# Attention and mixture-of-experts kernel: a new order of the calls of a period on four engines, and six of eight units in two 16-bit parts

### Which function is being tuned?

```
x  : 2 x 1024 x 256      ctx: 2 x 77 x 256      mask: 1 x 1 x 1024 x 77
x = x + attention(layernorm(x), ctx, ctx, mask)     # 16 heads of 16
x = x + moe(layernorm(x))

attention:  q = xn Wq^T + bq;  k = ctx Wk^T + bk;  v = ctx Wv^T + bv
            softmax(q k^T / 4, masked) v, then Wo and bo
moe:        logits = x2 w_router; softmax; top 2 of 8 experts; gates normalised
            slot of a token in its expert = running count; at most 768 per expert
            expert(t) = relu(t w1 + b1) w2 + b2     # 256 -> 1024 -> 256
            y = sum of the two experts' outputs, weighted by the gates
```

### What was edited?

Two things are done at once. First, six units (0, 1, 2, 4, 5, 6) are computed in two 16-bit parts and two (3, 7) in float32, where it was four and four. So `exps` has two activations for two more units, `rest_p` runs six times a period, and `times_v` has 24 16-bit matmuls and 4 float32 ones where it had 16 and 8. Second, the calls of a period stand in another order in all four loops, and a few waits follow them: the wait for bo_ready and three others goes from the end of period 0 to the middle of period 1.

TensorE, the end of period 0 and the start of period 1, before: the last rows of `scores_t` for unit 6, `turn_max`, unit 7 with the four extra waits, and unit 0 of the next tile.

The diff, cut to what the prediction speaks of:

```diff
@@ -86,7 +86,9 @@
-    NS = NG // 2
+    SPLIT = (0, 1, 2, 4, 5, 6)
+    PLAIN = (3, 7)
+    NS, NF = len(SPLIT), len(PLAIN)
...
@@ -529,20 +531,19 @@
             for i in range(NM + 2):
                 n = i - 2
+                if n >= 1:
+                    picks(n - 1)
                 if n >= 0:
                     norm2(n)
                 if i + 3 < NM:
                     norm1(i + 3)
-                if n >= 0 and i < NM:
-                    running(n)
-                if n >= 1:
-                    picks(n - 1)
                 if n == 1:
                     pool.wait_ge(S["zero_done"], 16 * (SLOTS // P // 8))
                 if n >= 1:
                     dispatch(n - 1)
-                if n >= 0 and i >= NM:
+                if n >= 0:
                     running(n)
...
@@ -662,11 +663,12 @@
                 src = ps[0:KV, ST + q % 2, :]
-                if q % 2:
-                    a.activation(pn[:, m % 2, q // 2, :], src, ACT.Exp).then_inc(S["exp_done"], 1)
+                if q in PLAIN:
+                    a.activation(pn[:, m % 2, PLAIN.index(q), :], src, ACT.Exp).then_inc(S["exp_done"], 1)
                     return
-                v_ = NS * m + q // 2
-                a.activation(phi[:, m % 2, q // 2, :], src, ACT.Exp)
+                j = SPLIT.index(q)
+                v_ = NS * m + j
+                a.activation(phi[:, m % 2, j, :], src, ACT.Exp)
                 if v_ >= 2:
                     act.wait_ge(S["lo_ready"], v_ - 1)
                 a.activation(pf[:, v_ % 2, :], src, ACT.Exp).then_inc(S["exp_done"], 1)
...
@@ -1376,57 +1382,55 @@
-                if units:
-                    scores_t(i, 0)
+                if n >= 1 and i < NM:
+                    positions(n - 1)
                 if front:
                     turn_xn(f)
+                if units:
+                    scores_t(i, 0)
...
                 if tail:
                     times_v(w, 0)
-                if units:
-                    scores_t(i, 1)
+                if nxt:
+                    scores(i + 1, 0)
                 if front:
                     project_q(f)
-                if nxt:
-                    scores(i + 1, 0)
-                if units:
-                    scores_t(i, 2)
+                if units:
+                    scores_t(i, 1)
                 if nxt:
                     scores(i + 1, 1)
                 if units:
-                    scores_t(i, 3)
+                    scores_t(i, 2)
                 if tail:
                     times_v(w, 1)
                 if nxt:
                     scores(i + 1, 2)
                 if units:
+                    scores_t(i, 3)
                     scores_t(i, 4)
-                if nxt:
-                    scores(i + 1, 3)
-                if units:
-                    scores_t(i, 5)
                 if slots:
                     turn_x2(n)
-                if units:
-                    scores_t(i, 6)
-                if tail:
-                    turn_o(w)
-                if nxt:
-                    turn_max(i + 1)
-                if i == 0:
+                if i == 1:
                     pe.wait_ge(S["wr_loaded"], 16)
                     pe.wait_ge(S["bo_ready"], 1)
                     pe.wait_ge(S["const_step"], 3)
                     pe.wait_ge(S["wo_copied"], 1)
+                if nxt:
+                    scores(i + 1, 3)
+                if units:
+                    scores_t(i, 5)
+                    scores_t(i, 6)
+                if tail:
+                    turn_o(w)
                 if slots:
-                    if n >= 1 and i < NM:
-                        positions(n - 1)
                     logits(n)
                 if units:
                     scores_t(i, 7)
+                if nxt:
+                    turn_max(i + 1)
                 if tail:
                     project_o(w)
```

136 lines of the change are left out of this document (68 added, 68 removed).

### Where does the old version spend its time?

The page is one execution under the profiler, slowest core; times in us unless marked ns, Lnnn a source line. Parts: engine busy times, 40 slices in busy tenths (PEclk is TensorE's granted clock), DMA queues, the critical chain, the costliest instruction groups (busy, mean ns, idle before and its releaser), DMA issues.

```text
span 554.1 us, 10225 instructions
## 1 busy us (share of the span) xinstructions
PE 474.3 (86%) x3757; PEld 444.1 (80%) x3757; DVE 284.8 (51%) x579; ACT 268.3 (48%) x507; POOL 234.0 (42%) x364
## 2 busy tenths in 40 slices
PE   5474989999898978515999999999999999999990
PEld 4353878787777857415999999999999999999990
DVE  3447274788775633211564563745537455465430
ACT  2225254466363541202866765567755577654520
POOL 4612021434744337473043643636436365363531
PEclk9879598999996865655999999999999999999995
DMA  8838289843273101213033341433414334131110
GB/s 259 199 109 265 78 229 279 218 115 123 88 210 115 49 30 48 68 67 117 1 122 101 129 133 39 159 116 141 130 29 165 114 113 147 27 97 38 48 38 1
DMA packets 51767, 63.07 MB, mean 114 GB/s; under 512 B 7515, under 2 KB 46474, under 8 KB 51598
## 3 DMA queue, kind: packets, MB, share of 16 engines
q1 hardware_dynamic: 36118, 41.10, 25.5%
q0 software_dynamic: 6144, 12.64, 6.9%
q10 hardware_dynamic: 9464, 8.79, 5.8%
HBM read 40.97 MB, written 25.72 MB: 120 GB/s over the span
## 4 chain that ended last, share of the span: by engine, by line
PE 59%; POOL 7%; issue 4%; DVE 3%; ACT 1%; DMA 1%; POOLq 0%; DVEq 0%; SPq 0%
PE ps L1161 16%; PE ps L1159 16%; PE ps L1160 16%; POOL expert_in L526 3%; PE ps L1441 2%; PE ps L1260 2%; PE ps L1285 1%; PE ps L1174 1%; PE ps L1304 1%; ACT rows L687 1%; POOL rstd L420 1%; POOL rows L515 1%; DMA xc<-expert_in 1%; DMA expert_in<-rows,sidx 0%; PE ps L1242 0%
## 5 line engine op out<-in xcount | busy, mean ns | idle before, releaser
L792 ACT ACTIVATE hf<-ps,bcol 128x256 f32<-128x256 f32 x192 | 80.0, 468 | 97.1 <-PE ps L1161 97.0
L1159 PE MATMUL ps<-wh,hh 128*128 128x256 f32 x384 | 109.5, 285 | 0.0
L1159 PE MATMUL ps<-xTh,wh 128*128 128x256 f32 x384 | 108.7, 283 | 0.0
L1161 PE MATMUL ps<-xTh,wl 128*128 128x256 f32 x384 | 108.6, 283 | 0.0
L1160 PE MATMUL ps<-xTl,wh 128*128 128x256 f32 x384 | 108.5, 282 | 0.0
L1161 PE MATMUL ps<-wh,hl 128*128 128x256 f32 x384 | 107.7, 280 | 0.0
L1160 PE MATMUL ps<-wl,hh 128*128 128x256 f32 x384 | 107.7, 280 | 0.0
L1110 DVE TENSOR_TENSOR hl<-hf,hh 128x512 fp32r<-128x512 f32 x96 | 66.6, 694 | 78.1 <-ACT hh L798 73.8
L575 POOL DMA_INDIRECT out<-yb,ctok x48 | 51.9, 1082 | 92.8 <-DVE yb L1125 84.3
L567 POOL DMA_INDIRECT acc<-out,ctok x48 | 69.3, 1444 | 37.4 <-issue 22.9
L1159 PEld LDWEIGHTS ps<-xTh,wh 128*128 128x128 f32 x384 | 73.9, 193 | 0.0
(11 more groups left out here) (163 smaller groups left out, 854.7 us busy)
## 6 DMA issues: line engine op xcount, KB each, us to landing
wraw<-in_L_ffn_w SPq DMA_DIRECT2D x16, 1024.0 KB
expert_in<-zrow ACTq DMA_DIRECT2D x6, 1032.0 KB, 7.6
xc<-expert_in SPq DMA_DIRECT2D x24, 258.0 KB
qs<-q_by_head SPq DMA_DIRECT2D x8, 768.0 KB, 5.9
q_by_head<-qh SPq DMA_DIRECT2D x16, 256.0 KB, 2.7
q_by_head<-ql SPq DMA_DIRECT2D x8, 256.0 KB, 3.8
out<-xs SPq DMA_DIRECT2D x4, 512.0 KB
xs<-in_x ACTq DMA_DIRECT2D x1, 1536.0 KB, 11.7
```

Source lines behind the costliest of these rows:

```text
L792: ins = a.activation(hf[:, i % 2, s * CH:(s + 1) * CH], ps[:, i, s * CH:(s + 1) * CH], ACT.Relu, bias=bcol[:, bass.ds(at(e * MT + 2 * i + ...
L1159: T.matmul(dst, sh, mh, start=first, stop=False)
L1161: return T.matmul(dst, sl, mh, start=False, stop=last)
```

### How fast was the old version?

| | |
|---|---|
| median of 3 runs | 553.75 us (552.66 to 555.41) |
| profiled execution | 555.85 us |
| its span, first to last instruction | 554.1 us |
| mean granted TensorE clock | 0.897 |
| TensorE busy | 474.3 us (86%) |
| VectorE, ScalarE, GpSimd busy | 284.8, 268.3, 234.0 us |
| attention loop, periods 0 to 9 | about 41 to 253.7 us |
| expert part | 253.7 to 554.1 us |

### What did the forecast say?

TensorE was taken as the bound in calm periods, VectorE some 4 us behind. Gains of 21.7 us less costs of 1.5 and 1.5 gave 18.7, so 537.2 profiled and a 536 us median; range 526 to 552 (leaving out 2 in 10).

### Faster or slower?

The edit saved 3.8% of the run time.

The changed kernel took 536.53 us (the median of 529.18, 535.3, 537.77 and 657.21 us), the kernel before 553.2 on the same chip. The ratio is 0.962, 95% interval 0.951 to 0.973. The profiled execution took 537.77 us with a span of 536.0, against 555.85 and 554.1: 18.1 us less. The forecast was 18.7 and 536.

What follows compares the result with a forecast made beforehand.

Steps and rivals of the forecast that it cites:

- Products with V: TensorE's attention products: exchanging two float32 units in each of 16 calls saves 13.6 us of TensorE time.
- rival C: No change, 553 us: the 13.6 us go into waits and shared-access costs are paid in all periods; chance 0.07.
- Period 0: First loop period: the bo_ready wait leaves, the bias chain stands earlier on VectorE; gain 2.0 us, bounds nothing to 5.75.
- Period 1: Second loop period: 0.70 + 1.30 us of products and 0.7 of waits; gain 2.7 us.
- q through memory: Store and reload of q, landing 23 to 27 us into period 1 against a need at 21 + 3; cost 1.5 us.
- Shared access: Periods 1 to 4: norm1's GpSimd operations move beside VectorE's subtraction and division; cost 1.5 us in all.
- Positions at the head of the period: TensorE's positions waits there for running; GpSimd's round of 14.7 us just fits, so cost 0.
- Period 5: Loop period 5: 1.4 us gained; the 1.30 us wait goes, but the maximum behind residual is late instead.
- period 6: Loop period 6: the 2.31 us wait and half clock stay; products gain 0.70 + 1.30, 2.0 us.
- Period 7: Last full period: norm2 before dispatch removes the 3.19 us wait for rows; gain 4.6 us, nothing for the clock.
- Closing part: Two closing periods: 2.6 us from products at half clock in period 8, 0.5 from picks before norm2 in the last.
- Rival B: Slower, 565 us: a TensorE wait at the head of periods 2 to 5 lowers the clock, about 25.5 us each; chance 0.13.

Runs made afterwards that it cites:

- e1: Kernel before, old order of calls, with six units split into two 16-bit parts and two in float32: 561.59 us, 0.996 of the kernel before.
- e2: Changed kernel's new order of calls, but four units split and four in float32: 552.71 us, 0.974 of the kernel before.
- e5: Changed kernel repeated unaltered on another chip: 536.01 us, 0.963 of the kernel before.
- e11: Changed kernel with the bias chain and TensorE's wait for it back in their old places in period 0: 537.45 us, 0.963 of the kernel before.
- e4: Changed kernel with VectorE's weight remainder of periods 4 and 5 moved ahead of the routing: 538.08 us, 0.957 of the kernel before.
- e3: Changed kernel with three row clearings in each of periods 1 and 2 moved, two behind the first exponential, one behind the last: 526.88 us, 0.937 of before.
- e7: Changed kernel, three clearings behind exponential 4 of period 0, three at period 1's end, first expert's weights behind q's fourth bounce: 526.33 us, 0.944 of before.
- e9: Changed kernel, weight remainders in period 8, clearings two each in periods 0, 1 and 2, expert weights behind q's fifth bounce: 516.83 us, 0.927 of before.
- e10: Changed kernel with GpSimd's second norm put back behind dispatch in period 7 alone: 547.61 us, 0.984 of the kernel before.
- e8: Changed kernel with the transfer moves of e7 and VectorE's weight remainders moved into period 8: 526.82 us, 0.944 of the kernel before.
- e12: Changed kernel with seven units split into two 16-bit parts and one in float32: 536.55 us, 0.965 of the kernel before.

### Why was the prediction right, and where it was wrong?

The time, 536.5 against 536, came out of terms that missed in both directions. That it agrees this well is luck. Kept in order:

- **Products with V, 13.6 us.** The thinner stretch is there (1.54 us, where it took 2.27 before), but as a gain in the time it was over-sized: 0.4% alone (e1), about 6 us under the new order (e1, e2, e5). This is what rival C, given 0.07, says of the split; its time held for the split alone (e1), its waits I read from one trace.
- **The order as such** was under-sized: I gave it the waits of the earlier trace rows only, some 8 us. It gave 2.6% alone, 15 us (2.0% by all executions of e2).
- **Period 0, 2.0.** 3.3 by the start times; e11 gives 3.0 for the chain's place. The walk put period 1 at 55.2; it began at 51.98. 1.9 us of that are an earlier start of the loop, which is no gain of the change: the same code began it at 38.27 in e5 and at 40.97 in e4. The rest is the chain's own length. I walked it with the 4.0 us of the earlier trace rows, but two of its operations (L1038, L1040) took 1.15 and 1.22 us there beside norm1 on GpSimd (53.39 and 54.51); in its new place, with GpSimd idle, the same two take 0.33 and 0.47 (L1040, L1042) and the chain 2.4.
- **Period 1, 2.7.** 4.4, at a clock of 0.82 behind a 1.84 us wait at the end of period 0; 7.4 in e5, at full clock.
- **q through memory, 1.5 us, bounds 0 to 3.5 in period 2 and up to 1 in period 3.** This is the step that failed: 5.71 and 4.58 us (7.34 and 5.97 in e5), and lower clock behind them. My landing time was right, 23 to 27 us into period 1, and it was 27.1, but by two errors that cancel: the store went out at 9.8 us instead of 11 to 12 and the load at 13.5 instead of some 18, and then landed in 13.6 us instead of 5.2 to 8.9, since I never asked what stands in the other queue at the new time. The need was wrong: I set it at 21 + 3 = 24 us, and it came at 21.4, since period 1 became shorter (19.14) and the first scores come 2.25 us into the next. So part of what period 1 won was waited for in period 2: in e5, where period 1 took 16.12 us, the wait is 7.34. e3, e7 and e9 show the cause: with the clearings out of the way the loads land in 5.3 to 8.1 us (e7, e9), and in e9 period 2 has no wait and takes 16.8 us where the changed kernel took 23.9.
- **Shared access, 1.5 us.** Mis-placed. Beside the moved norm1 VectorE's subtraction took 0.68 and its division 0.41 us as ever; GpSimd's second operation was lengthened instead, from 1.04 to 1.70 us (123.90). The price was paid by `running` beside the weight remainder, 2.1 us in each of two periods, on the way to TensorE. The Trainium skill (GPSIMD Engine Reference, Key points) has it that VectorE instructions with two SBUF inputs contend with GpSimd. The trace agrees, and it adds the direction: the one that began first went on. VectorE's remainder began at 136.50 and the addition at 136.54, and the addition was held; in the earlier trace rows GpSimd began at 120.67 and the cast at 120.69, and the cast was held.
- **Positions at the head of the period, "just fits, 0".** 3.74 and 1.79 us. I had counted the round of GpSimd at 14.7 us and named the case of 1 us late; I had not put the remainder beside it. Some 1.5 of the 3.74 us are the stop ahead of the routing, of which the kernel before shows nothing; without it and without the remainder it does just fit (e9 has no wait at the heads of periods 5 and 6).
- **Period 5, the wait of 1.30 goes; period 6, wait and half clock stay.** The waits for residual and maximum both went; half clock in period 6 stayed (0.61), behind a 1.79 us wait of another kind. In period 6 the gain was right (2.5 against 2.0) with the wrong wait; period 5, 1.4 forecast, gained nothing (21.59 against 21.40).
- **Period 7, 4.6.** The wait for rows went, as forecast, and the clock came with it, which I had left out: 8.1 (e10: 6.6 of it is the norm's place).
- **Closing part, 3.1.** 5.1.
- **Period 3 at 17.5 to 18.5 us, VectorE busy 16.3 or more.** 23.9 here because of the wait; undisturbed periods take 16.8 us in e9, with VectorE at 13.6 to 15.4. The mark that would make the prediction wrong (waits over 2 us in periods 2 to 5, clock 0.8 or less, first scores over 3 us late for qs) was in fact met: on its account the route was wrong, and larger gains at both ends of the loop made up for it.
- **Rival B**, a wait at a period's head, between 1.30 and 2.31 us or more, behind which the clock falls: its mechanism came in periods 5 (3.74 us, clock 0.80) and 6 (1.79 us, 0.61), not in four.

### What carries over to other kernels?

When a call is moved forward, its transfers move with it: list, for the new time, what each queue already has in flight, bulk writes from another engine above all, and put these into the gaps between the short latency-bound ones, here two at a time. Then ask again when the data is needed, since a shorter period brings the need forward too. A long VectorE instruction on SBUF is placed by what short GpSimd operation it may hold and who waits for that. And a sum of saved matmul time is only worth what a run with that part alone gives; here the order made it visible.

### What did the runs show that was not expected?

- A 128x2048 subtraction on VectorE held a 128x8 GpSimd addition for its whole length, 2.30 us instead of 0.20; it is not held in proportion to its size. The reverse made the bias chain of the kernel before 4.0 us long instead of 2.4.
- A third 1 MB clearing issued behind two others can keep ScalarE's queue, and the activations behind it: 5.34 us in e7 and 5.49 in e8, 4.65 in e12, 2.27 in e2, where the first two took 0.4 to 1.3. In period 0 of e7 the third took 1.44 us, and 3 us behind the pair in the changed kernel 0.38, so a third one is not always held.
- In the changed kernel, its repeat, six of its variants and e1, VectorE and ScalarE stand idle once or twice in the loop for 0.7 to 3.7 us, mostly together, with a releaser that the profile calls remote. The kernel before, e2, e4, e9 and e12 show none. With one trace of each, that does not tell whether it belongs to an order or to an execution: the changed kernel's two traces have it at different operations on VectorE, ahead of the routing in period 4 and, in e5, in period 5. In e5 it falls on the sum in period 5 (timeline of VectorE, ScalarE, TensorE):

```profile
148.86 0.96 DVE L899 TENSOR_REDUCE osum<-ps 128x256 f32<-128x768 f32 x1 [2.50 <-remote]
...
150.40 0.59 ACT L667 ACTIVATE pn<-ps 78x512 f32<-78x512 f32 x1 [2.92 <-remote]
...
150.70 0.31 PE L1221 MATMUL ps<-mb,identb 128*128 128x312 bf16 x1 [2.30 <-DVE nm L871]
```

TensorE lost 2.30 us behind it there, 3.27 us in e8. What it is stays open. e9 has none and e8 has, and period 5 takes 16.81 us in e9 and 24.46 in e8: 7.6 of the 8.4 us by which the loop is shorter in e9's trace. How much of what e9 gains comes from its finer plan is therefore not shown.
